# Cross-attention with a feed-forward layer: values of two key groups in one product, context as stationary operand

## What was changed

The context is now the stationary operand (128 tokens at a time), and Wv of two key groups (256 columns) the moving one, so values come out with tokens on partitions. One product serves two groups; a loop body is two groups with two blocks, four steps (c = 0 to 3), with a product of values in c = 0 and c = 3. In c = 1 and c = 2 the first tile of the output projection moves ahead of the scores. The values are kept in three slots. The bias of the values is added to the attention output (its weights sum to one). The staging buffer of Wk and Wv is gone: Wk is loaded into the buffer of the scores, and Wv of two groups into that of the probabilities, between two uses; the turned probabilities share the buffer of the scores.

```diff
-        wkv_stage = sb("wkv_stage", [P, 2, KT, HD])
-        v_hi = sb("v_hi", [P, NT, HD], F32R)
+        v_hi = sb("v_hi", [P, 3, NT, HD], F32R)
-        vT = probs[:, 1, :, :].rearrange("p x m -> p (x m)")
-        probsT = sb("probsT", [P, 2, 512])
         scoresT = sb("scoresT", [P, 2, 512])
+        probsT = scoresT
+        wk_stage = scoresT[:, 0, :].rearrange("p (k n) -> p k n", k=KT)
+        wv_stage = probs[:, :, :, :].rearrange("p i x m -> p (i x m)").rearrange("p (k n) -> p k n", k=KT)
...
+            def load_qkv(g, half, pair=None):
+                G = half * NKV + g
+                sp.wait_ge(q23_ready, G)
                 sp.dma_start(wq_stage[:, :, :], wq_heads[g]).then_inc(wq_loaded, 16)
+                if pair is not None:
+                    sp.wait_ge(v_mm, G * 2)
+                    sp.wait_ge(turned_back, G * 4 - 2)
+                    sp.dma_start(wv_stage, wv_pairs[pair]).then_inc(wv_loaded, 16)
+                sp.wait_ge(k_mm, G * NG)
+                sp.wait_ge(pT_ready, G * 4 - 2)
+                sp.dma_start(wk_stage, wk_heads[g]).then_inc(wk_loaded, 16)
...
                 q_hi_part(S + 1, 1)
-                if next_qkv:
-                    q01_hi_part(G + 1)
+                if next_kv:
+                    wk_hi_part(G + 1)
+                if c == 2 and next_kv:
+                    wv_hi_part(pair + 1)
                 q_hi_part(S + 1, 2)
...
             def proj_v(n):
-                t = slice(n * GT, (n + 1) * GT)
-                product(bank(B_VT), [((wkv_hi[:, 1, k, :], wkv_lo[:, 1, k, :]), (cT_hi[:, k, t], cT_lo[:, k, t]))
-                                     for k in range(KT)]).then_inc(vT_mm, 1)
-
-            def turn_v(S):
-                pe.wait_ge(vT_done, S + 1)
                 for j in range(NT):
-                    mm = nc.tensor.transpose(bank(B_V)[:, j * P:(j + 1) * P], vT[:, j * P:(j + 1) * P], ident[:, :])
-                mm.then_inc(v_mm, 1)
+                    t = slice((n * NT + j) * P, (n * NT + j + 1) * P)
+                    o = bank(B_V[j // 2]).rearrange("p (s t d) -> p s t d", s=2, d=HD)[:, :, j % 2, :]
+                    mm = product(o, [((cT_hi[:, k, t], cT_lo[:, k, t]), (both(wv_hi, k), both(wv_lo, k))) for k in range(KT)])
+                    if j % 2 == 1:
+                        mm.then_inc(v_mm, 1)
...
-                pe.wait_ge(q_ready, S * GQ + (GQ + 1))
-                if m == 0:
-                    pe.wait_ge(wv_ready, G + 2)
-                proj_v(m)
+                if c == 0 or c == 3:
+                    pe.wait_ge(q_ready, S * GQ + (GQ + 2))
+                    if c == 3:
+                        pe.wait_ge(wv_ready, pair + 2)
+                    proj_v(m)
+                else:
+                    if n == 0:
+                        pe.wait_ge(wo_ready, G + 1)
+                    project_out(S, True, (0,))
...
                 scores(0)
-                turn_v(S + 1)
                 scores(1)
...
-            pe.wait_ge(wv_ready, 1)
-            pe.wait_ge(q_ready, 1)
-            proj_v(0)
             pe.wait_ge(q_ready, GQ)
-            pe.wait_ge(xT_ready, 2 * NT)
             scores(0)
-            turn_v(0)
             scores(1)
+            pe.wait_ge(wv_ready, 1)
+            pe.wait_ge(xT_ready, 2 * NT)
+            proj_v(0)
```

More of the change, by code:

```diff
@@ L265, in _ @@
             sp.wait_ge(q01_ready, 1)
-            with sp.Fori(1, NKV) as g:
-                load_qkv(g, 0)
-                load_wo(g, 0)
+            load_qkv(1, 0)
+            load_wo(1, 0)
+            with sp.Fori(1, NKV // 2) as p:
+                load_qkv(p * 2, 0, p)
+                load_wo(p * 2, 0)
+                load_qkv(p * 2 + 1, 0)
+                load_wo(p * 2 + 1, 0)
             load_x(2)
             load_ctx(2, (0, 1))
-            load_qkv(0, 1)
+            load_qkv(0, 1, 0)
+            load_x(3)
+            load_wo(0, 1)
             load_ctx(2, (2, 3))
-            load_wo(0, 1)
-            load_x(3)
             load_ctx(3)
@@ L280, in _ @@
             load_wo(1, 1)
-            with sp.Fori(2, NKV) as g:
-                load_qkv(g, 1)
-                load_wo(g, 1)
+            with sp.Fori(1, NKV // 2) as p:
+                load_qkv(p * 2, 1, p)
+                load_wo(p * 2, 1)
+                load_qkv(p * 2 + 1, 1)
+                load_wo(p * 2 + 1, 1)
             sp.wait_ge(q23_ready, 2 * NKV)
@@ L313, in wk_part, with wv_part @@
                 pool.wait_ge(wk_hi_done, G + 1)
[L314 to L318, removed]
+                low_part(wk_lo[:, :, :], wk_stage, wk_hi[:, :, :]).then_inc(wk_ready, 1)
+            def wv_part(pair):
+                pool.wait_ge(wv_hi_done, pair + 1)
+                for k in (0, 2):
+                    last = low_part(wv_lo[:, k:k + 2, :], wv_stage[:, k:k + 2, :], wv_hi[:, k:k + 2, :])
+                last.then_inc(wv_ready, 1)
             def q_part(G, first, hi_done, ready):
@@ L490, in swap_sum, with low_scores_out @@
                 swap(far_sum, row_sum).then_inc(sum_swapped, 1)
-            def low_scores_out(S, i):
+            def low_scores_out(S, i, keys_staged=None):
                 act.wait_ge(s_mm, S * 2 + (i + 1))
+                if keys_staged is not None:
+                    act.wait_ge(wk_ready, keys_staged)
+                if i == 0 and not (isinstance(S, int) and S == 0):
+                    act.wait_ge(pT_ready, S * 2)
                 for e in range(2):
@@ L510, in o_hi_parts, with step @@
                     copy(o_hi[:, 2 * r:2 * r + 2, :, b, :].rearrange("p t h l -> p (t h) l"),
-                         bank(B_O[i]).rearrange("p (x l) -> p x l", l=L)).then_inc(o_hi_done, 1)
-            def step(S, G, n, refill=None):
+                         bank(B_O[i]).rearrange("p (x l) -> p x l", l=L), v_bias[:, :]).then_inc(o_hi_done, 1)
+            def step(pair, c, refill=None):
+                S, G, n = pair * 4 + c, pair * 2 + c // 2, c % 2
                 turning = refill is not None
@@ L517, in step @@
                 next_kv = n == 0 and not (turning and not new_ctx)
+                q3 = B_X[refill][0] if turning and n == 0 else None
                 if new_ctx and n == 1:
@@ L539, in step @@
                     xT_hi_parts(refill)
+                if turning and n == 1:
                     q_hi_part(S + 1, 3)
@@ L543, in step @@
                     o_hi_parts(S)
-                    q_hi_part(S + 1, 3)
+                    q_hi_part(S + 1, 3, q3)
                 if next_qkv:
+                    q01_hi_part(G + 1)
                     q23_hi_part(G + 1)
-                if new_ctx:
[L548 to L554, removed]
+                if c == 3:
+                    v_hi_part(pair * 2 + 2, 0, 0)
+                if c == 0:
+                    v_hi_part(pair * 2 + 1, 1, 0)
+                low_scores_out(S + 1, 0, G + 2 if next_kv else None)
+                if c == 3:
+                    v_hi_part(pair * 2 + 2, 0, 1)
+                if c == 0:
+                    v_hi_part(pair * 2 + 1, 1, 1)
+                low_scores_out(S + 1, 1)
+                if new_ctx:
+                    ctx_hi_parts(refill, (2, 3))
                 if next_kv:
@@ L598, in _ @@
             xT_hi_parts(1)
[L599 to L601 removed]
+            low_scores_out(0, 0, 1)
             low_scores_out(0, 1)
+            v_hi_part(0, 0, 0)
+            v_hi_part(0, 0, 1)
             swap_max(0)
@@ L609, in _ @@
             for half in range(HALVES):
[L610 to L614, removed]
+                p0 = half * NKV // 2
+                with act.Fori(p0, p0 + 3) as p:
+                    for c in range(4):
+                        step(p, c)
+                step(p0 + 3, 0)
+                step(p0 + 3, 1)
+                step(p0 + 3, 2, refill=2 * half + 2)
                 if half == 0:
-                    step(S0 + (STEPS - 1), G0 + (NKV - 1), 1, refill=2 * half + 3)
+                    step(p0 + 3, 3, refill=2 * half + 3)
             last_step(HALVES * STEPS - 1)
@@ L758, in y_sum, with step @@
                 nc.vector.tensor_tensor(acc[:, t, :], bank(B_Y[j]), acc[:, t, :], ALU.add).then_inc(y_left, 1)
-            def step(S, half, n, refill=None):
+            def step(pair, half, c, refill=None):
+                S, G, n = pair * 4 + c, pair * 2 + c // 2, c % 2
                 turning = refill is not None
-                if turning and refill == 2 * HALVES:
-                    dve.wait_ge(ffn_loaded, 32)
-                    nc.vector.tensor_tensor(wq_stage[:, :, :], wq_stage[:, :, :], mask_stage, ALU.mult).then_inc(ffn_masked, 1)
+                q3 = B_X[refill][0] if turning and n == 0 else None
                 if turning and n == 1:
@@ L777, in step @@
                     xT_lo_parts(refill)
+                if turning and refill == 2 * HALVES:
+                    dve.wait_ge(ffn_loaded, 32)
+                    nc.vector.tensor_tensor(wq_stage[:, :, :], wq_stage[:, :, :], mask_stage, ALU.mult).then_inc(ffn_masked, 1)
```

(116 more changed lines are left out.)

145 lines of the change are left out of this document (77 added, 68 removed).

## What the kernel has to compute

```python
x = x + xattn(layernorm(x), ctx, Wq, bq, Wkv, bkv, Wo, bo)
x = x + layernorm(x) @ (ffn_W * mask).T
# xattn, heads grouped by 4 on one key group:
q = (query @ Wq + bq).reshape(B, L, NKV, G, HDIM)
k_, v_ = jnp.split(kv @ Wkv + bkv, 2, axis=-1)
scores = jnp.einsum('blkgd,bmkd->bkglm', q, k) * scale
o = jnp.einsum('bkglm,bmkd->blkgd', softmax(scores), v)
return o.reshape(B, L, NHEAD * HDIM) @ Wo + bo
```

## Baseline

| what | before |
|---|---|
| median of 3 runs | 1096.45 us |
| profiled execution, its own time | 1097.7 us |
| its span | 1095.9 us |
| granted TensorE clock, mean | 0.996 |
| TensorE matmuls busy | 1072.7 us (98%) |
| TensorE weight loads busy | 894.5 us (82%) |
| VectorE busy | 780.5 us (71%) |
| ScalarE busy | 545.6 us (50%) |
| GpSimd busy | 244.2 us (22%) |
| DMA, over the span | 61 GB/s |

### Profiler output for the unedited kernel

One profiled execution on the slowest core, in us unless ns is written; L12 is line 12 of the kernel. 1 busy time (PEld: TensorE's weight loads), 2 busy tenths in 40 slices (PEclk: granted clock), 3 DMA queues, 4 the chain that ended last, 5 costly groups with the idle time before them and its releaser, 6 DMA issues.

```text
span 1095.9 us, 15387 instructions
## 1 busy us (share of the span) xinstructions
PE 1072.7 (98%) x5568; PEld 894.5 (82%) x5568; DVE 780.5 (71%) x1351; ACT 545.6 (50%) x1060; POOL 244.2 (22%) x197
## 2 busy tenths in 40 slices
PE   6899999999999999999999999999999999999998
PEld 5788888888888888887888888888888888887887
DVE  6787666676766666777867767666677776668893
ACT  5654546454554545456663544545454554645420
POOL 2360404031040404006162210404031030402100
PEclk9999999999999999999999999999999999999999
DMA  6530202001030302203441020202011030200222
GB/s 211 183 97 0 96 0 88 8 34 62 0 96 0 96 0 67 86 1 110 159 165 49 8 88 0 96 0 96 0 48 48 0 96 0 86 0 2 76 96 96
DMA packets 49894, 66.93 MB, mean 61 GB/s; under 512 B 4176, under 2 KB 22096, under 8 KB 49872
## 3 DMA queue, kind: packets, MB, share of 16 engines
q1 hardware_dynamic: 49872, 66.64, 18.4%
HBM read 60.34 MB, written 6.29 MB: 61 GB/s over the span
## 4 chain that ended last, share of the span: by engine, by line
PE 88%; DVE 8%; ACT 1%; issue 1%; POOL 1%; DMA 1%; SPq 0%; DVEq 0%; ACTq 0%
PE ps L882 77%; PE ps L933 5%; PE ps L944 4%; DVE scoresT L702 1%; PE ps L924 1%; PE ps L893 1%; DVE stats L641 1%; DVE probs L705 1%; DVE x_stage L667 1%; DVE acc L758 1%; POOL wo_lo L310 0%; DVE row_max L707 0%; DMA x_stage<-x 0%; DVE probs L731 0%; ACT far_max L404 0%
## 5 line engine op out<-in xcount | busy, mean ns | idle before, releaser
L310 POOL TENSOR_TENSOR wo_lo<-wo_stage,wo_hi 128x512 fp32r<-128x512 f32 x64 | 80.8, 1295 | 667.7 <-ACT wo_hi L404 556.7
L882 PE MATMUL ps<-xT_hi,wq_hi 128*128 128x512 f32 x512 | 202.9, 396 | 0.1
L882 PE MATMUL ps<-wo_hi,o_hi 128*128 128x512 f32 x512 | 199.7, 390 | 0.5 <-DVE o_lo L624 0.5
L882 PE MATMUL ps<-wo_lo,o_hi 128*128 128x512 f32 x512 | 199.6, 390 | 0.0
L882 PE MATMUL ps<-xT_lo,wq_hi 128*128 128x512 f32 x512 | 199.6, 390 | 0.0
L882 PE MATMUL ps<-xT_hi,wq_lo 128*128 128x512 f32 x512 | 199.2, 389 | 0.0
L882 PE MATMUL ps<-wo_hi,o_lo 128*128 128x512 f32 x512 | 199.2, 389 | 0.0
L625 DVE SCALAR_TENSOR_TENSOR q_lo<-ps,bias_now,q_hi 128x512 fp32r<-128x512 f32 x128 | 95.1, 748 | 130.7 <-ACT q_hi L404 130.7
L702 DVE TENSOR_TENSOR scoresT<-ps,scoresT 64x512 f32<-64x512 f32 x128 | 87.9, 686 | 95.0 <-ACT scoresT L404 93.0
L404 ACT ACTIVATE q_hi<-ps,bias_now 128x512 fp32r<-128x512 f32 x128 | 88.1, 689 | 124.2 <-PE ps L882 124.1
L882 PEld LDWEIGHTS ps<-xT_hi,wq_hi 128*128 128x128 f32 x512 | 96.2, 188 | 23.4 <-DVE wq_lo L844 0.6
(11 more groups left out here) (96 smaller groups left out, 1854.5 us busy)
## 6 DMA issues: line engine op xcount, KB each, us to landing
wo_stage<-wo SPq DMA_DIRECT2D x16, 1024.0 KB, 5.4
wq_stage<-wq SPq DMA_DIRECT2D x15, 1024.0 KB, 5.7
wkv_stage<-wkv SPq DMA_DIRECT2D x32, 256.0 KB, 5.0
acc<-x SPq DMA_DIRECT2D x4, 1024.0 KB, 5.4
x_stage<-x SPq DMA_DIRECT2D x3, 1024.0 KB, 7.7
wo_stage<-ctxT SPq DMA_DIRECT2D x8, 256.0 KB, 5.4
ctx_stage<-ctxT SPq DMA_DIRECT2D x8, 256.0 KB, 3.5
out<-acc SPq DMA_DIRECT2D x2, 1024.0 KB, 5.0
```

The lines of the kernel that those rows point to most:

```text
L310: return nc.gpsimd.tensor_tensor(lo, stage, f32(hi), ALU.subtract)
L882: mm = nc.tensor.matmul(o, a, b, start=(3 * n + i == 0), stop=(3 * n + i == last))
```

## Measured

The kernel needs nearly the same time, 0.41% more.

The changed kernel takes 1101.54 us (median of 7 runs, 1100.49 to 1103.8) against 1096.69 us of the kernel before in the same runs: a ratio of 1.0041, 95% interval 1.0031 to 1.0051. It is slower by 0.4%. The profiled executions differ by 3.1 us (spans of 1099.0 and 1095.9 us), and it is these 3.1 us that the trace can place.

What follows compares the result with a forecast made beforehand. The prediction took TensorE to bound the kernel and summed -15.7 (transposes) + 4 (product) - 4.2 (first scores) + 2 (staging) to about -14 us, so 1082.5 us, 8 times in 10 between 1075 and 1091.

Steps and rivals of the forecast that it cites:

- TensorE bounds the kernel: Whole kernel: TensorE, at 98% of the span with matmuls back to back in a steady step, sets the time.
- Transposes removed: TensorE's stream, all 32 steps: the four transposes of V go, 0.49 us a step, 15.7 us gained.
- Product added: Product of V: twice the instructions for the same columns, 5.7 us against 5.5, about 4 us lost over 16 products.
- First scores: At the start: the first V product covers TensorE's single wait for scores to leave their banks, 4.2 us gained.
- Staging: Seven steps also splitting Wv: Wk lands near 304, ScalarE falls behind, first output projection waits 0.3 us; 2 us lost.
- The strongest way to a slower time: Wk and Wv land near 307, ScalarE holds back copies, TensorE waits 29 us: 1108 us; chance of slower 0.06.

## Review

### Why the prediction was wrong

The forecast was 1082.5 us, 14 us faster; measured were 1101.5 us, 5 us slower. The main cause: the three steps that turn a new block of x (TensorE transposes it after VectorE has normalised it; steps 14, 15 and 30 of 0 to 31) are paced by VectorE, not by TensorE. The change takes TensorE's work from between the scores and the turning in these steps and adds to it elsewhere, so what it saves there is lost in waiting: TensorE's waits ahead of the three turnings grew from 0.3, 0 and 2.5 us to 4.8, 3.0 and 4.8. Against an ordinary step without a turning (of the same place c in the loop body) the turnings cost the kernel before 4.3, 2.9 and 6.1 us (35.74, 34.32 and 37.52 against 31.46) and the changed one 8.4, 6.5 and 8.7 us (37.21, 37.81 and 37.51 against 28.8, 31.3 and 28.8). That is 10.4 us more, where the loop gains 0.7 us for each of eight pairs of groups. With the normalisation of x moved a step ahead of all three turnings, and all else as in the changed kernel, the three steps fell to 33.15, 34.00 and 32.06 us and the kernel to 1090.9 us, 10.7 us less.

Point by point:

- "TensorE bounds the kernel ... so the change is worth what it does to TensorE's stream, plus the waits it opens or closes": this is the step that failed. It read one steady step and the share of 98%, and took them for all 32 steps; waits at the turnings were put at nothing. At a turning VectorE has the softmax of one step, the statistics and scaling of 512 tokens and the splits of the queries in one row. Before the change the first tile of x was scaled about 22 us after the scores ended, and at the first turning TensorE got there 21.9 us after them, with a wait of 0.28 us: level. The value product was what stood ahead of the scores in such a step; the first output tile (2.7 us) was moved up into its place, so TensorE now gets to the turning after 19.2 us (467.61 to 486.84), while VectorE's chain is as long as before, and waits 4.82 us.
- The third turning, step 30, shows it barest: it took 37.52 us before and 37.51 us after, though the change took the transposes (0.49 us) and a value product (2.72 us) out of it: the turning began 24.1 us after the scores, where it had begun 24.4 us after them. And when 52 useless matmuls were put into the three waits, 11.8 us of work by their distance of 0.227 us, the added work cost nothing: the kernel took 1098.2 us, 3.3 us less than without.
- Two things made the waits longer than VectorE's chain alone. In the turnings at c = 2, x goes into the banks of the queries, and so it also waits for the split of the queries, which VectorE does after the scaling: first tile scaled from 489.03 on, turning at 491.66. And TensorE's granted clock fell to 0.50 in the wait, so that 16 transposes took 3.60 us where the kernel before took 1.75; with the useless matmuls in the wait it stayed at 1.00 and they took 2.12. With the old order around the turnings put back (other banks, first output tile behind the scores, fourth query product ahead of the attention) the kernel took 1095.2 us, 6.3 us less than changed and 0.2% less than before; which of these three gave it stays open.
- Transposes removed, 15.7 us: right. From the attention of an ordinary step c = 1 to the next, where there is now neither a transpose nor a value product, it is 28.26 us, and 31.46 - 0.49 - 2.72 is 28.25.
- Product added, about 4 us: nearly right. One costs 5.75 us where two cost 5.44, so 16 cost about 5 us. (The rounded figures of the forecast, 5.7 and 5.5, give 3.)
- First scores, 4.2 us: the wait is gone, and by step 3 the changed kernel is 3.4 us ahead, 2.7 of them beyond what the loop gives.
- Staging, 2 us for a late Wk that puts ScalarE behind with its output copies: the size was somewhat low, the way of it right. TensorE does wait for the output split in the steps c = 2, where it is 28.7 to 29.0 us from one attention to the next instead of 28.26, some 3 us in all, and in four of six such steps the chain that ended last passes through the transfer of Wk. That transfer takes 2.7 us, not 5.0, and ScalarE waited for it 1.7 us in the whole run; the more of it is ScalarE's copies of 0.63 and 1.04 us ahead of the output copies. With the copy of Wv behind the output copies these steps fell to 28.26 us and the loop gained 1.0 to 1.3 us in each half, but the turnings lost it again, and the time did not change.
- The strongest way to a slower time was Wk and Wv landing late and holding ScalarE, for 29 us of waits: nothing of that size happened. The slower time came another way, through VectorE. (With the forecast's own terms that way ends at 1109.5 us, not 1108.)

Gains and losses by the spans: 2.7 us at the start, about 6 in the loop and 0.5 in the step behind the second turning (31.94 us before, where an ordinary step takes 31.46) are gained; 10.4 at the turnings and 1.8 from the last scores to the end are lost. By this sum the changed kernel is about 3 us slower; 3.1 were measured.

How far this goes: VectorE's chain held the kernel before as well. With the normalisation ahead of two turnings (its third block is loaded too late for that) it took 1091.1 us, 5.1 us less than without, and the changed kernel with all three ahead 1090.9 us. So the move makes up for the slowdown, but even then the change as a whole gains nothing that can be told: of the 14 us forecast none is left. In that run of the changed kernel TensorE still waits 5.8 us around the turnings for splits that VectorE writes, and the kernel before with two blocks ahead 0.2; the end of the kernel costs it 1.8 us as well. Of those 1.8 us the moved feed-forward tile explains 0.3 at most; the rest was not settled.

### What to carry to other kernels

A share of 98% is a mean over steps with different limits. Before work is taken off the busiest engine, look at the few steps that are not like the steady one, and ask there which engine ends last: work removed between two points that another engine sets is gained only until the busy engine gets there before the other one does, and the same work added in a step that the busy engine bounds is paid in full. If work can be put in either step, it belongs where the engine would wait.

### What the runs showed of the hardware

- Adding work to TensorE made the kernel faster: 52 matmuls in three waits, 3.3 us less. TensorE was idle from 486.84 to 491.66; the granted clock was 1.00 up to 489.4, 0.50 from there to 496.2 and 1.00 again behind it. All 16 transposes (491.66 to 495.26) and the first attention matmuls behind them ran at 1.2 GHz.
- With a stationary operand of 128 x 128 and 256 moving columns, the matmuls of the value product start 0.120 us apart, as those of the scores do; the profile counts one weight load for each matmul. Twice as many matmuls and weight loads for the same columns cost 6%: 5.75 us for 48, against 5.44 us for 24 of 512 columns.
